# A one-core transformer kernel: norms behind products in the first stage, four tiles a step in a feed forward, and products that nobody reads on TensorE

## The chip, the cores and the metric

The kernel runs on one core of one Trainium2 chip. The metric is the device time of one execution in microseconds (us); lower is better. TensorE is written PE below, its weight loads PEld, VectorE DVE, ScalarE ACT, GpSimd POOL, and the queue that issues most transfers SP.

## What is computed

Tokens x: 4 x 1024 rows of 256 numbers, all in fp32, with a context of 64 rows per batch. Each line adds a block to x, and `ln` is a layer norm without gain:

```python
x = x + softmax(mask(ln(x) @ ctx.T / 16)) @ ctx               # first stage, with the scores of the experts
x = x + balanced_experts(ln(x))                               # 8 experts, each takes 512 rows by score
x = x + heads16(ln(x), ctx); x = x + top1_experts(ln(x))
t = ln(x)                                                     # "layer 2"
z = ln1(t + V_o(t)); z = ln2(z + heads8(z, ctx))
x = x + ln3(z + relu(z @ lin1 + b1) @ lin2 + lin2_b)          # the feed forward of the change
x = x + ternary_product(quantise(ln(x) * gamma + beta))
x = x + heads16(ln(x), ctx); x = x + gated_experts(ln(x))
```

The balanced experts read `n = ln(h) * g0 + b0` with `h = ln(x)` (a norm of a norm), their scores are `n @ centroids`, and their residual is `x + h + experts`.

## The kernel before

A tile is 128 rows (one a partition) by 256 columns; 32 tiles lie in one on-chip buffer `x`. The stages follow one another with a barrier of all engines between two. In a stage each engine has its own program, written out in full: `over_tiles` with `run_lagged` (or `flat`) goes through the tiles and calls every step of the engine with a lag of its own, so (3, weigh) works on the tile three behind the newest one. Each engine does its steps strictly in the order of that list, and waits on semaphores (`wait_ge`, `at_least`) for the others. No planner is involved: the lists of (lag, step) are the order.

`context_attention` (lines 186 to 418) is the first stage. SP loads constants, then x and the mask in 8 chunks, and passes `tiles_loaded` on only after it has issued all 16 transfers (lines 240 to 242). Per tile: DVE statistics (L112, L114) and the normalised `h` (L127), PE turns `h` (L141, `turn_h`), ACT copies it out of PSUM (L146, `copy_h`), PE multiplies with the context (L395), DVE masks and takes the maximum (L305 to L310), ACT the exponential with its sum (L357), DVE divides (L314, L318), PE turns that (L389), ACT copies (L352), PE mixes the context (L403), DVE adds to x (L323). Then two norms one behind the other (`outer`, `inner`): statistics and a pass on DVE each, powers on POOL (L119, L122), gain and shift on POOL (L273, L275), x + h on POOL (L279); PE turns `n`, ACT copies it and keeps it in `rows` (L363), PE multiplies with the centroids (L414), ACT writes the scores (L371). SP stores `rows` for the experts' gathers (L251).

`feed_forward` (lines 1644 to 1801) works on one tile at a time: a norm with gain and shift (DVE L127, POOL L1738, L1740), PE turns it, 16 products of 128x128 by 128 for the 1,024 hidden columns (L1788), relu with bias by ACT (L1770) and DVE (L1687) on half each, 8 products of 256 columns (L1798), and behind that three norms with passes on DVE and POOL (L1694 to L1754) and the peak (L1727) that the quantiser needs. `quantised_product` follows behind a barrier.

fp32 products are two records each in the profile, transposes and bf16 products one.

## Time and profile before

| | |
|---|---|
| median of 3 runs | 2269.39 us (2268.57 to 2273.99) |
| the profiled execution: its time, its span | 2279.7 us, 2278.0 us |
| mean granted PE clock | 0.932 |
| busy: PE, PEld, DVE, ACT, POOL | 1971.2, 1488.6, 1295.6, 708.9, 1028.6 us |
| first stage: span start to the last `rows` kept | 0 to 205 us |
| balanced experts, heads 16 | 209 to 536, 536 to 756 us |
| top-1 routing and experts | 756 to 1112 us |
| layer 2: diagonal part and heads | 1118 to 1325 us |
| feed forward | 1326 to 1610 us |
| quantised product, heads 16, gated experts | 1610 to 2278 us |

The profiled execution is a single one, taken with the profiler on; its rows give starts and durations, and sums are made against its own 2279.7 us. The granted clock is 1.00 where PE has its full clock and 0.50 where it has half.

### The profile page before, as it was taken

The numbers are of one execution on the slowest core, as the hardware profiler recorded it, in microseconds if no ns is written. First come the engines' busy times: TensorE is split into PE (matmuls) and PEld (weight loads), VectorE is DVE, ScalarE is ACT, GpSimd is POOL, SyncE is SP. The second block draws the span as 40 slices with busy tenths as digits, with TensorE's granted clock in tenths as the row PEclk, the third lists the DMA queues.
The fourth block names the chain that finished last, engine by engine and source line by source line (L and its number), as shares of the span: only waits on it lengthen the run. The fifth ranks groups of instructions, "written<-read, shape, count | busy, mean of one in ns | idle before, by whom it ended". The sixth has DMA issues, their size and how long they took to land. (4 is left out here: it accounts for less than half of the span.)

```text
span 2278.0 us, 35312 instructions
## 1 busy us (share of the span) xinstructions
PE 1971.2 (87%) x11838; PEld 1488.6 (65%) x11838; DVE 1295.6 (57%) x3474; ACT 708.9 (31%) x1624; POOL 1028.6 (45%) x1768
## 2 busy tenths in 40 slices
PE   5884499995999869999799989997479997999995
PEld 3552266664888859999678878887168884344442
DVE  5885777503777440000289848998767762454452
ACT  1331122221555612222144521111135542333341
POOL 4885133432333534444178738999212210124335
PEclk9999999997999579999899999999569996999998
DMA  7002032321000258888400000000000000112111
GB/s 269 29 20 106 10 116 68 114 70 33 22 25 8 75 223 324 327 327 332 153 26 27 9 1 1 1 1 1 1 1 2 2 1 9 38 29 49 37 32 44
DMA packets 57984, 168.57 MB, mean 74 GB/s; under 512 B 10125, under 2 KB 36237, under 8 KB 45069
## 3 DMA queue, kind: packets, MB, share of 16 engines
q0 software_dynamic: 18048, 100.42, 12.0%
q1 hardware_dynamic: 39758, 65.90, 9.2%
q8 instruction: 98, 1.61, 0.3%
q14 instruction: 80, 0.66, 0.1%
HBM read 144.27 MB, written 22.02 MB: 73 GB/s over the span
## 5 line engine op out<-in xcount | busy, mean ns | idle before, releaser
L1506 DVE COPY e_res<-banks 128x256 f32<-128x256 f32 x39 | 16.6, 425 | 270.9 <-PE banks L1468 270.9
L567 PEld LDWEIGHTS banks<-h_vbd,h_pT 128*128 128x128 f32 x1280 | 152.8, 191 | 21.8 <-ACT h_pT L710 20.1
L567 PE MATMUL banks<-h_vbd,h_pT 128*128 128x34 f32 (+1 forms) x1280 | 158.1, 277 | 1.5 <-ACT h_pT L710 1.5
L119 POOL TENSOR_TENSOR h_ln_rstd<-h_ln_mv,eps 128x1 f32<-128x1 f32 x64 | 12.1, 190 | 316.3 <-DVE h_ln_mv L114 316.3
L1460 PEld LDWEIGHTS banks<-e_rowsT,e_w 128*128 128x128 f32 x1248 | 147.3, 194 | 6.4 <-DMA e_w<-in_w2b 4.5
L1460 PE MATMUL banks<-e_rowsT,e_w 128*128 128x128 f32 x1248 | 147.6, 277 | 4.1 <-DMA e_w<-in_w2b 4.1
L1468 PE MATMUL banks<-e_w,e_hid 128*128 128x256 f32 x624 | 147.4, 379 | 0.0
L1062 PE MATMUL banks<-ae_w,ae_hid 128*128 128x256 f32 x512 | 123.9, 385 | 0.0
L1788 PEld LDWEIGHTS banks<-ff_hT,sec 128*128 128x128 f32 x1024 | 120.7, 194 | 4.2 <-issue 1.8
L1788 PE MATMUL banks<-ff_hT,sec 128*128 128x128 f32 x1024 | 121.2, 277 | 2.1 <-ACT ff_hid L1770 1.6
L1052 PE MATMUL banks<-ae_rowsT,ae_w 128*128 128x512 f32 x256 | 122.0, 605 | 0.8 <-ACT ae_rowsT L970 0.8
L1468 PEld LDWEIGHTS banks<-e_w,e_hid 128*128 128x128 f32 x624 | 112.6, 190 | 12.1
L146 ACT ACTIVATE h_hT<-banks 128x256 f32<-128x256 f32 x96 | 36.9, 384 | 254.6 <-PE banks L141 254.6
L1798 PE MATMUL banks<-sec,ff_hid 128*128 128x256 f32 x512 | 115.6, 379 | 0.0
L1062 PEld LDWEIGHTS banks<-ae_w,ae_hid 128*128 128x128 f32 x512 | 93.4, 190 | 22.5 <-issue 12.3
L656 DVE TENSOR_REDUCE h_mx<-banks 128x16 f32<-128x1024 f32 (+1 forms) x96 | 100.2, 1044 | 8.7 <-PE banks L545 8.6
L1798 PEld LDWEIGHTS banks<-sec,ff_hid 128*128 128x128 f32 x512 | 94.9, 190 | 11.6
L660 DVE TENSOR_TENSOR h_p<-banks,h_mx 128x1024 f32<-128x1024 f32 (+1 forms) x96 | 100.5, 1047 | 3.3
L710 ACT ACTIVATE h_pT<-banks 128x512 f32<-128x512 f32 x160 | 95.6, 597 | 15.2 <-PE banks L556 15.2
L556 PE MATMUL banks<-sec,h_p 128*128 128x128 f32 x640 | 98.8, 278 | 1.4 <-ACT h_pT L710 1.1
L1495 ACT ACTIVATE e_hid<-banks 128x512 f32<-128x512 f32 x78 | 46.6, 597 | 171.6 <-PE banks L1460 171.6
L975 ACT ACTIVATE ae_hid<-banks,sec 128x512 f32<-128x512 f32 x64 | 44.0, 687 | 165.4 <-PE banks L1052 165.4
(424 smaller groups left out, 4795.5 us busy)
## 6 DMA issues: line engine op xcount, KB each, us to landing
e_w<-in_w1b POOLq DMA_DIRECT2D x39, 1024.0 KB, 5.6
e_w<-in_w2b POOLq DMA_DIRECT2D x39, 1024.0 KB, 7.7
ae_w<-in_w1a SPq DMA_DIRECT2D x8, 1024.0 KB, 5.2
ae_w<-in_w2a SPq DMA_DIRECT2D x8, 1024.0 KB, 7.5
h_got<-expert_results SPq DMA_DIRECT2D x64, 128.0 KB, 2.0
ge_spread<-gates SPq DMA_DIRECT2D x16, 512.0 KB, 6.5
x<-in_x SPq DMA_DIRECT2D x8, 512.0 KB, 6.3
normed_rows<-rows SPq DMA_DIRECT2D x8, 512.0 KB
```

Source lines behind the costliest of these rows:

```text
L556: last = nc.tensor.transpose(p_bank[:, j * P:(j + 1) * P], p[:, at:at + P], ident)
L567: last = nc.tensor.matmul(mix_bank[:, j * W:(j + 1) * W], pT[:, at:at + P], v4[:, t // TPB, j, :], start=True, stop=True)
L656: nc.vector.tensor_reduce(mx[:, :].rearrange("p (g h) -> p g h", g=G), by_head, AX, ALU.max).then_inc(shifted, 1)
L660: nc.vector.tensor_tensor(p[:, q * WIDE:(q + 1) * WIDE].rearrange("p (g h j) -> p g h j", g=G, j=KEYS), by_head, mx[:, :].rearrange("p (g ...
L710: nc.scalar.activation(pT[:, at:at + 512], p_bank[:, :], ACT.Copy).then_inc(p_copied, 1)
L1052: last = nc.tensor.matmul(ps[3 + f % 3][:, :], w1s[:, at:at + P], rowsT[:, c * SHARE:(c + 1) * SHARE], start=(c == 0), stop=(c == DC - 1))
L1062: last = nc.tensor.matmul(ps[6 + a // 2][:, a % 2 * D:(a % 2 + 1) * D], hid[:, f * SHARE + a * P:f * SHARE + (a + 1) * P], w2s[:, (g * FC ...
L1460: last = nc.tensor.matmul(ps[1 + (t * BLOCKS + j) % 3][:, f % PER * P:(f % PER + 1) * P], w1s[:, at:at + P], rowsT[:, q * D + c * P:q * D ...
L1468: last = nc.tensor.matmul(ps[4 + q][:, 0:D], hid[:, f * P:(f + 1) * P], w2s[:, at:at + D], start=(f == 0), stop=(f == FC - 1))
L1495: nc.scalar.activation(hid[:, j * HALF:(j + 1) * HALF], ps[1 + (t * BLOCKS + j) % 3][:, :], ACT.Gelu).then_inc(hid_set, 1)
L1788: last = nc.tensor.matmul(ps[1 + half][:, j * P:(j + 1) * P], lin1[:, c, f * P:(f + 1) * P], hT[:, q * D + c * P:q * D + (c + 1) * P], sta ...
L1798: last = nc.tensor.matmul(ps[3 + q][:, 0:D], hid[:, q * F + f * P:q * F + (f + 1) * P], lin2[:, f, :], start=(f == 0), stop=(f == FC - 1))
```

## The change

First stage. The first norm's mean is taken out of the constants (the context's columns and the weighted centroids have their column means taken off), so PE turns and multiplies x itself, and the factor of the norm is applied to the product by DVE (L340). The scores of the experts come out of the same two products: 8 more columns in each (`columns`, `mixture`), added by DVE (L361) and scaled once at the end. Of the norm of a norm only one pair of statistics is left; POOL makes both factors from it (`find_sum_factors`, five small instructions), and ACT writes `rows` and x in two passes with a factor and an offset (`keep`, L402 and L405). Gain and shift move into the balanced experts' copy on ACT, which reads them from `affine0`, 512 single numbers that SP loads one a partition (`affine2` likewise in layer 2). Tiles start when their chunk has landed. On PE a bf16 product of 512 columns on a constant tile (`keep_busy`, L463) stands three times a tile between the others; its result is not read.

Feed forward. Four tiles form a step: hidden products are 512 columns wide (L1884), relu is ACT's alone, and the second products (L1893) of hidden block f come behind the hidden products of block f+1. Gain and shift of the norm before go into ACT's copy; the norms behind are two passes of DVE each, without the norm-of-norm pass.

The core of the diff ("..." for what is left out):

```diff
+                with nc.allow_non_contiguous_dma(reason="512 numbers, one a partition"):
+                    sp.dma_start(k.affine0[:, :], k.d_rows[0:2 * D].rearrange("(j p) -> p j", p=P)).then_inc(affine_loaded, 16)
                 for c in range(CHUNKS):
-                    each = TILES // CHUNKS
-                    part = slice(c * each * P, (c + 1) * each * P)
-                    sp.dma_start(x[:, c * each * D:(c + 1) * each * D].rearrange("p (t d) -> p t d", d=D),
-                                 k.d_x[part, :].rearrange("(t p) d -> p t d", p=P)).then_inc(chunk_loaded[c], 16)
-                    sp.dma_start(mask[:, c * each * KEYS:(c + 1) * each * KEYS].rearrange("p (t j) -> p t j", j=KEYS),
-                                 k.d_mask[part, :].rearrange("(t p) j -> p t j", p=P)).then_inc(chunk_loaded[c], 16)
-                for c in range(CHUNKS):
-                    sp.wait_ge(chunk_loaded[c], 32)
-                    sp.sem_inc(tiles_loaded, TILES // CHUNKS)
-                sp.dma_start(k.rows[:, :], k.d_rows.partition_broadcast(P)).then_inc(rows_loaded, 16)
-
+                    load(c)
...
+                def find_sum_factors(t, q, _):
+
+                    mean, var = sum_mv[:, 2 * t:2 * t + 1], sum_mv[:, 2 * t + 1:2 * t + 2]
+                    pool.wait_ge(sum_stats, t * 2 + 2)
+                    nc.gpsimd.tensor_scalar(both3[:, 0, t:t + 1], var, LN_EPS, None, ALU.add).then_inc(sum_factors, 1)
+                    nc.gpsimd.tensor_scalar(both3[:, 1, t:t + 1], var, 1.0 + LN_EPS, LN_EPS ** 2, ALU.mult, ALU.add).then_inc(sum_factors, 1)
+                    pool.wait_ge(sum_factors, t * 3 + 2)
+                    nc.gpsimd.tensor_tensor(both3[:, :, t:t + 1], both3[:, :, t:t + 1], k.neghalf.unsqueeze(1).to_broadcast([P, 2, 1]),
+                                            ALU.pow).then_inc(sum_factors, 1)
+                    pool.wait_ge(sum_factors, t * 3 + 3)
+                    nc.gpsimd.tensor_scalar(less3[:, :, t:t + 1], both3[:, :, t:t + 1], mean, -1.0, ALU.mult, ALU.mult).then_inc(sum_set, 1)
+                    nc.gpsimd.tensor_scalar(grow[:, t:t + 1], both3[:, 0, t:t + 1], 1.0, None, ALU.add).then_inc(sum_set, 1)
+                flat([(5, find_sum_factors), (0, find_factor)])
...
-                over_tiles(dve, lambda u: run_lagged(u, [(1, apply), (8, inner_apply), (3, weigh), (2, soften), (0, stats),
-                                                         (6, outer_apply), (5, add), (5, outer_stats)]), 8)
...
+                    nc.vector.tensor_tensor(x[:, cols(t)], ps[6 + q][:, 0:D], x[:, cols(t)], ALU.add).then_inc(added, 1)
+                    dve.wait_ge(soft, t * SOFT + 2)
+                    nc.vector.tensor_tensor(by_expert[:, :, t:t + 1], ps[6 + q][:, D:MIXED].unsqueeze(2),
+                                            rated[:, r * EXPERTS:(r + 1) * EXPERTS].unsqueeze(2), ALU.add).then_inc(score_set, 1)
+                    dve.wait_ge(added, t + 1)
+                    nc.vector.bn_stats(sum_st[:, 6 * q:6 * q + 6], x[:, cols(t)]).then_inc(sum_stats, 1)
+                    dve.wait_ge(sum_stats, t * 2 + 1)
+                    nc.vector.bn_aggr(sum_mv[:, 2 * t:2 * t + 2], sum_st[:, 6 * q:6 * q + 6]).then_inc(sum_stats, 1)
+
+                nc.vector.memset(idle[:, :], 1.0).then_inc(idle_set, 1)
+                centre()
+                flat([(3, weigh), (2, soften), (0, stats), (4, add)])
...
+                    act.wait_ge(sum_set, t * 2 + 2)
+                    nc.scalar.activation(rows[:, cols(t)], x[:, cols(t)], ACT.Identity, scale=both3[:, 1, t:t + 1],
+                                         bias=less3[:, 1, t:t + 1]).then_inc(kept, 1)
+                    act.wait_ge(kept, t + 1)
+                    nc.scalar.activation(x[:, cols(t)], x[:, cols(t)], ACT.Identity, scale=grow[:, t:t + 1],
+                                         bias=less3[:, 0, t:t + 1]).then_inc(grown, 1)
+                flat([(1, copy), (3, copy_attention), (2, exponential), (5, keep)])
...
-                over_tiles(pe, lambda u: run_lagged(u, [(1, turn_h), (4, turn_attention), (1, score), (4, mix),
-                                                        (9, turn_n), (9, rate)]), 9)
+                def keep_busy(t, q, _):
+
+                    nc.tensor.matmul(ps[5][:, :], idle[:, 0:P], idle[:, :], start=True, stop=True)
+                pe.wait_ge(idle_set, 1)
+                flat([(1, score), (0, keep_busy), (3, turn_attention), (0, keep_busy), (0, turn), (0, keep_busy), (3, mix)])
...
-                over_tiles(dve, lambda u: run_lagged(u, [(1, apply), (0, stats), (5, apply_post), (9, inner_apply),
-                                                         (2, hidden), (2, bias), (7, outer_apply), (6, add_x),
-                                                         (6, outer_stats), (10, peak_of), (3, add)]), 10)
...
+                def add_norm(t, q, _):
+                    part = w[:, q * D:(q + 1) * D]
+                    dve.wait_ge(post_stats, t * 2 + 2)
+                    at_least(dve, x_set, t - 1)
+                    nc.vector.scalar_tensor_tensor(part, y[:, cols(t)], mean(post_mv, t), row("g3"), ALU.subtract,
+                                                   ALU.mult).then_inc(gained, 1)
+                    dve.wait_ge(gained, t + 1)
+                    dve.wait_ge(post_set, t + 1)
+                    dve.wait_ge(shifted, t + 1)
+                    nc.vector.scalar_tensor_tensor(x[:, cols(t)], part, one(post_rstd, t), x[:, cols(t)], ALU.mult,
+                                                   ALU.add).then_inc(x_set, 1)
+                    dve.wait_ge(x_set, t + 1)
+                    nc.vector.bn_stats(sum_st[:, 6 * q:6 * q + 6], x[:, cols(t)]).then_inc(sum_stats, 1)
+                    dve.wait_ge(sum_stats, t * 2 + 1)
+                    nc.vector.bn_aggr(both(sum_mv, t), sum_st[:, 6 * q:6 * q + 6]).then_inc(sum_stats, 1)
+
+                def norm_of_norm(t, q, _):
+                    part = v[:, q * D:(q + 1) * D]
+                    dve.wait_ge(sum_stats, t * 2 + 2)
+                    at_least(dve, n_set, t - 1)
+                    nc.vector.scalar_tensor_tensor(part, x[:, cols(t)], mean(sum_mv, t), row("gamma"), ALU.subtract,
+                                                   ALU.mult).then_inc(gained_n, 1)
+                    dve.wait_ge(gained_n, t + 1)
+                    dve.wait_ge(sum_set, t + 1)
+                    nc.vector.scalar_tensor_tensor(y[:, cols(t)], part, one(sum_rstd, t), row("beta"), ALU.mult,
+                                                   ALU.add).then_inc(n_set, 1)
+                    dve.wait_ge(n_set, t + 1)
+                    nc.vector.tensor_reduce(peak[:, t:t + 1], y[:, cols(t)], AX, ALU.max,
                                             apply_absolute_value=True).then_inc(peaked, 1)
-                over_tiles(dve, lambda u: run_lagged(u, [(1, apply), (0, stats), (5, apply_post), (9, inner_apply),
-                                                         (2, hidden), (2, bias), (7, outer_apply), (6, add_x),
-                                                         (6, outer_stats), (10, peak_of), (3, add)]), 10)
+                flat([(AHEAD + 5, add_norm), (AHEAD + 4, add), (0, stats), (AHEAD + 6, norm_of_norm)])
...
+                flat([(AHEAD + 4, find_post_factor), (0, find_factor), (AHEAD + 5, find_sum_factor), (1, scale), (AHEAD, shift)])
...
+                for at in range(1 - AHEAD, TILES):
+                    s, i = at // N, at % N
+                    if at >= 0:
+                        hidden(s, 2 * i)
+                    if 0 <= at + AHEAD - 1 < TILES:
+                        normalise(at + AHEAD - 1)
+                    if at >= 0:
+                        hidden(s, 2 * i + 1)
+                    if 0 <= at + AHEAD - 2 < TILES:
+                        copy(at + AHEAD - 2)
...
+                for t in range(N):
+                    turn(t)
+                for s in range(STEPS - 1):
+                    hidden(s, 0)
+                    hidden(s, 1)
                     for f in range(FC):
-                        if f % HALF == 0:
-                            pe.wait_ge((act_set, dve_set)[f // HALF], t + 1)
-                        last = nc.tensor.matmul(ps[3 + q][:, 0:D], hid[:, q * F + f * P:q * F + (f + 1) * P], lin2[:, f, :],
+                        sums(s, f)
+                        if f + 2 < FC:
+                            hidden(s, f + 2)
+                        if f % 2 == 0:
+                            turn((s + 1) * N + f // 2)
+                s = STEPS - 1
...
```

How the orders move. PE in the middle of the first stage, one tile's round, before:

```order
L389 MATMUL banks<-sec,ca_attn 128x128
L395 MATMUL banks<-sec,ca_hT 128x64 x2
L403 MATMUL banks<-sec,ca_attnT 128x256
L141 MATMUL banks<-sec,ca_n 128x128 x2
L414 MATMUL banks<-sec,ca_nT 128x8 x2
L141 MATMUL banks<-sec,ca_h 128x128 x2
```

and now (`ca_xT` is x turned, `ca_prob` the weights, `ca_idle` the constant tile):

```order
L445 MATMUL banks<-ca_columns,ca_xT 128x72 x2
L463 MATMUL banks<-ca_idle 128x512
L454 MATMUL banks<-sec,ca_prob 64x128
L463 MATMUL banks<-ca_idle 128x512
L436 MATMUL banks<-sec,x 128x128 x2
L463 MATMUL banks<-ca_idle 128x512
L459 MATMUL banks<-ca_mixture,ca_attnT 128x264
```

The round has one copy of a turned tile to wait for instead of two, and three products on the constant tile. ACT at the same place, one round before:

```order
L363 ACTIVATE rows<-ca_n 128x256
L146 ACTIVATE ca_nT<-banks 128x256
L371 ACTIVATE scores<-banks 128x8
L146 ACTIVATE ca_hT<-banks 128x256
L352 ACTIVATE ca_attnT<-banks 64x128
L357 ACTIVATE ca_prob,ca_total<-ca_logit,ca_negmax 128x64
```

and now:

```order
L386 ACTIVATE ca_xT<-banks 128x256
L398 ACTIVATE ca_attnT<-banks 64x128
L392 ACTIVATE ca_prob,ca_total<-ca_logit,ca_negmax 128x64
L402 ACTIVATE rows<-x,ca_less,ca_both 128x256
L405 ACTIVATE x<-x,ca_less,ca_grow 128x256
```

The copy that the next score needs stands behind the two passes of `keep`. PE in the middle of the feed forward, one tile before:

```order
L141 MATMUL banks<-sec,ff_h 128x128 x2
L1798 MATMUL banks<-sec,ff_hid 128x256 x8
L1788 MATMUL banks<-ff_hT,sec 128x128 x16
```

and now, about half of a tile's share of a step of four:

```order
L1893 MATMUL banks<-sec,ff_hid 128x256 x4
L1884 MATMUL banks<-sec 128x512 x2
L1875 MATMUL banks<-sec 128x128 x2
L1893 MATMUL banks<-sec,ff_hid 128x256 x4
L1884 MATMUL banks<-sec 128x512 x2
```

A turned tile (L1875) now serves the next step, and the sums of a hidden block stand behind the next block's products.

## Rows read from the trace of the kernel before

**Rows 1.** Busy time of the engines in two stretches (PE, PEld, DVE, ACT, POOL, PE clock, DMA).
```profile
56.00:120.00 64.00, 53.94 (x176) 35.34 (x174) 55.94 (x185) 20.92 (x82) 55.80 (x119) 1.00 0.07 25
...
1342.00:1580.00 238.00, 224.53 (x1511) 207.51 (x1510) 203.95 (x567) 43.69 (x154) 207.48 (x387) 1.00 0.00 1
```

**Rows 2.** Timeline, start of the first stage (start, length, engine, what, [idle before <-releaser]).
```profile
6.63 0.23 DVE L289 CAST ident<-sec 128x128 bf16<-128x128 f32 x1 [5.38 <-DMA sec<-in_sec]
...
18.72 0.43 DVE L112 BATCH_NORM_STATS2 ca_ln_st<-x 128x6 f32<-128x256 f32 x1 [11.86 <-SPq L242]
...
22.08 1.11 PE L395 MATMUL banks<-sec,ca_hT 128*128 128x64 f32 x4 [0.47 <-ACT ca_hT L146]
```

**Rows 3.** Timeline, one round of the first stage on PE and ACT.
```profile
100.37 0.69 PE L141 MATMUL banks<-sec,ca_n 128*128 128x128 f32 x2
...
101.59 1.02 PE L414 MATMUL banks<-sec,ca_nT 128*128 128x8 f32 x4 [0.53 <-ACT ca_nT L146]
...
102.92 0.42 PE L389 MATMUL banks<-sec,ca_attn 128*128 128x128 f32 x1
103.22 0.38 ACT L146 ACTIVATE ca_hT<-banks 128x256 f32<-128x256 f32 x1 [0.40 <-PE banks L141]
103.50 0.26 ACT L352 ACTIVATE ca_attnT<-banks 64x128 f32<-64x128 f32 x1
...
103.66 1.11 PE L395 MATMUL banks<-sec,ca_hT 128*128 128x64 f32 x4 [0.32 <-ACT ca_hT L146]
...
103.93 0.35 ACT L357 ACTIVATE ca_prob<-ca_logit,ca_negmax 128x64 f32<-128x64 f32 x1 [0.17 <-DVE ca_negmax L310]
104.19 0.19 ACT L357 ACTIVATION_READ_ACCUMULATOR ca_prob<-ca_logit,ca_negmax 128x1 f32 x1
...
104.28 0.40 ACT L363 ACTIVATE rows<-ca_n 128x256 f32<-128x256 f32 x1
...
105.85 0.69 PE L141 MATMUL banks<-sec,ca_n 128*128 128x128 f32 x2
```

**Rows 4.** Timeline, the last tile kept in the first stage.
```profile
205.08 0.41 ACT L363 ACTIVATE rows<-ca_n 128x256 f32<-128x256 f32 x1
```

**Rows 5.** Groups by line on ACT: a pass with a factor and an offset (count | busy, mean ns).
```profile
L1349 ACT ACTIVATE r_rows<-x,r_offset,r_rstd 128x256 f32<-128x256 f32 x32 | 19.1, 596 | 8.5 <-POOL r_offset L1336 8.2
```

**Rows 6.** Timeline, 512-column products at full clock (balanced experts).
```profile
330.70 3.67 PE L1052 MATMUL banks<-ae_rowsT,ae_w 128*128 128x512 f32 x8
```

**Rows 7.** Timeline, 512-column products at half clock (gated experts).
```profile
1903.08 3.75 PE L2080 MATMUL banks<-ge_hT,secA 128*128 128x512 f32 x4 [0.87 <-ACT ge_encT L2192]
```

**Rows 8.** Busy time and PE clock: a rise, and a fall in the gated experts.
```profile
1908.00:1912.00 4.00, 3.31 (x4) 0.84 (x3) 0.00 (x0) 0.65 (x1) 0.00 (x0) 0.62 0.00 0
...
2240.00:2252.00 12.00, 8.01 (x16) 3.49 (x15) 3.37 (x11) 2.90 (x5) 9.88 (x14) 0.73 0.00 0
```

**Rows 9.** The same view, the quantised product.
```profile
1610.00:1665.00 55.00, 32.34 (x135) 10.83 (x136) 42.97 (x135) 12.29 (x32) 0.00 (x0) 0.50 0.00 0
```

**Rows 10.** Timeline of the feed forward: first products, one tile, last products, last peak.
```profile
1326.25 0.43 DVE L112 BATCH_NORM_STATS2 ff_pre_st<-y 128x6 f32<-128x256 f32 x1 [0.90 <-PEq L162]
...
1331.06 5.31 PE L1788 MATMUL banks<-ff_hT,sec 128*128 128x128 f32 x32 [0.47 <-ACT ff_hT L146]
...
1458.00 3.62 PE L1798 MATMUL banks<-sec,ff_hid 128*128 128x256 f32 x16
...
1577.71 7.07 PE L1798 MATMUL banks<-sec,ff_hid 128*128 128x256 f32 x32
...
1609.19 0.42 DVE L1727 TENSOR_REDUCE peak<-y 128x1 f32<-128x256 f32 x1 [1.06 <-POOL y L1754]
```

**Rows 11.** One line: a DVE pass with two on-chip inputs (ns: least, median, most).
```profile
L1166 DVE SCALAR_TENSOR_TENSOR x<-h_got,gate,x x32: 471/950/954, 1130.4 to 1288.2; 128x256 f32<-128x256 f32 x32
```

**Rows 12.** Groups by line on POOL: a power, and a gain on 256 columns.
```profile
L1738 POOL TENSOR_TENSOR ff_h<-ff_h,rows 128x256 f32<-128x256 f32 x32 | 25.1, 783 | 21.4 <-DVE ff_h L127 21.4
...
L122 POOL TENSOR_TENSOR ff_pre_rstd<-ff_pre_rstd,neghalf 128x1 f32<-128x1 f32 x32 | 17.6, 548 | 2.5
```

More of the change, by code:

```diff
@@ new lines, in hidden @@
+                def hidden(s, f):
+                    if f == 0:
+                        pe.wait_ge(copied, (s + 1) * N * DC)
+                    at_least(pe, hid_set, s * FC + f - 2 if f > 2 else s * FC)
+                    for c in range(DC):
+                        at = (s % 2 * DC + c) * WIDE
+                        last = nc.tensor.matmul(ps[1 + f % 3][:, :], lin1[:, c, f * P:(f + 1) * P], hT[:, at:at + WIDE],
+                                                start=(c == 0), stop=(c == DC - 1))
+                    last.then_inc(hid_made, 1)
```

524 lines of the change are left out of this document (284 added, 240 removed).

## The prediction

> **What bounds the kernel now.** I read the busy time by stretches first, then the timeline of the two rewritten stages. Everything else runs the same program behind a barrier, so what these two stages save is saved by the whole; only the ends of the two stages matter, not their engines' shares.
>
> In the first stage no engine is full: between 56 and 120 us DVE is busy 55.9 of 64 us and PE 53.9 [rows 1]. The round of a tile is 5.48 us (100.37 to 105.85), and it is closed by PE waiting for ACT twice: PE turns `n` at 100.37 and cannot start the product L414 before ACT has copied it, at 101.59 (idle 0.53 <-ACT); it turns `h`, ACT copies it at 103.22, and L395 starts at 103.66 (idle 0.32 <-ACT) [rows 3]. PE is in order, so everything between adds up. The products run at half clock: the 128x128 transpose takes 0.42 us here. The view prints a granted clock of 1.00 for this stretch [rows 1], and the durations contradict it. Nothing is recorded before the clock's first change, I take it, so durations decide. The first scores start at 22.08 because DVE waits 11.86 us for SP, until 18.72, although the constants are there at 6.63 [rows 2]. The last tile is kept at 205.08 [rows 4].
>
> In the feed forward PE is busy 224.5 of 238 us, with DVE at 204.0 and POOL at 207.5 close behind [rows 1]. First hidden product at 1331.06, last product ends at 1577.71 + 7.07 = 1584.8, so 253.7 us for 32 tiles, 7.93 a tile; the last peak ends at 1609.19 + 0.42 = 1609.6 [rows 10]. A tail of 24.8 us is DVE and POOL alone.
>
> **First stage, start.** SP no longer holds the tiles back, but the program in front grows: 512 single numbers are loaded ahead of the chunks, and PE makes the constants (32 records, at half clock about 0.24 us each where they are short: L395's four take 1.11 [rows 3], so about 8 us with DVE between them). The bounds are 6.63, the constants' landing, plus 4 (nothing but PE's last sixteen records) and today's 22.08. I take the first score at 16: nearest to 6.63 + 8 with some 1.5 us for the small transfer, for which no row has a price (0 to 5 us).
>
> **First stage, the round.** PE, DVE and ACT each do less, so the question is what loop closes the round. PE's order is score, idle product, turned weights (L454), idle product, turned x, idle product, mix. ACT's is copy, copy of the weights, exponential, two passes of `keep`. The turned weights stand behind the score, the score behind ACT's copy, and that behind the two passes and the exponential of the round before, which stand behind the copy of the weights turned before. Along it:
> - PE done to ACT's copy of the weights: 102.92 + 0.42 to 103.50, 0.16; the copy 0.26; exponential to `keep` 103.93 to 104.28, 0.35 [rows 3].
> - two passes of 0.596 [rows 5], the second waiting for the first: 1.25.
> - copy of x 0.38, to PE 0.06 [rows 3].
> - PE: the four records of the score, then an idle product, then the turned weights. At half clock 1.04 + 0.43 + 0.42. The 1.04 and 0.42 are L395's and L389's [rows 3]; a bf16 pass of 512 columns is half of an fp32 record of them, 3.75 / 4 / 2 = 0.47 with the end of the group in it [rows 7], so 0.43. At full clock half of each (0.52, 0.21, 0.24), since eight such records take 3.67 [rows 6].
>
> Sum: 2.46 on ACT, and 1.89 or 0.97 on PE: **4.35 us at half clock, 3.43 at full clock.** DVE had 55.9 / 64 x 5.48 = 4.8 us a tile in 17 instructions; 14 are left, three passes over 256 columns are gone, and POOL has no wide instruction left to slow it. Below 3.9 even in proportion, so it fits. POOL: three powers of 0.55 before [rows 12], two now, hidden. `keep` waits for POOL's factors, which come from a tile one lag earlier; they are in time as long as add and the statistics (about 1 us) and POOL's five small instructions (about 1.7 us) fit in a round.
>
> **The clock.** Whether the idle products raise it I judge by busy time. In a half-clock round PE would stream 0.43 x 3, and with the rest some 3.3 of 4.35 us, 75%; at full clock 1.65 of 3.43, 48%. In the gated experts the clock rose in a stretch in which PE was busy 3.31 of 4 us, groups of 3.75 us with 0.87 idle between; it fell where PE was busy 8.01 of 12 us [rows 7, 8]. In the quantised product it never rose, at 32.3 of 55 us [rows 9]. So the new stage lies above the point where it rose and, once up, below where it fell. I expect it up for part of the time and take **3.8 us**, between the two ends.
>
> The Trainium skill (TensorE: Matmul & The Clock Gate, Part 4: PE-mode transpose) says that transposes do not count as activity for the clock. By it the three transposes of a round add nothing to what the idle products give, and the stage would tend to the half-clock sum, 4.35 a round.
>
> Score of the last tile at 16 + 31 x 3.8 = 133.8, and 6.5 us of latency to its `keep` (mask, exponential, turn, mix, statistics, factors, one round and a half). The first five rounds have no passes of `keep` in them: less 3. 137.3 against 205.1: **67.8 us saved**. The two DVE instructions at the end (256 columns each, below 1 us) lie beside SP's last store.
>
> **Balanced experts.** 16 copies get a factor and an offset. Two stand before the first product: about 0.1 us each. Nothing. **Layer 2**: 512 single numbers stand between SP's row loads; those are rings of four with a large load in the same place already. 0 to 2 us; I take 1.
>
> **Feed forward, start.** PE needs four turned tiles. POOL makes a factor (a power of 0.55 [rows 12] and two small instructions beside it, by estimate 0.2 each with gaps: 1.1) and gain and shift of the tile before (2 x 0.78 [rows 12]) in turn, and ACT copies tile 3 only after it has normalised tile 4: 1326.25 [rows 10] + 0.85 (two statistics at 0.43) + 5 x 1.1 + 3 x 1.55 + about 1.5 = 1338.8. That is 7.7 us later than today.
>
> **Feed forward, the step.** Four tiles: hidden products 32 records of 512 columns, 4 x 3.67 less three ends of 0.17: 14.1; second products 4 x 3.62 = 14.5 [rows 6, 10]; eight transposes, 0.9. 29.5, so 7.4 a tile. Wider products gain nothing by themselves. What goes is PE's wait for the turned tile and POOL's gain and shift on PE's path. ACT's relu is 0.69 of each 1.8 us of hidden products, hidden. 1338.8 + 3 (half clock at first, as today) + 8 x 29.5 + 1 = 1578.8, 6.0 earlier than today.
>
> **Feed forward, tail.** The last four tiles' sums end 3.6 us apart and DVE follows at about 4 to 4.5 a tile. Behind the last product remain add and statistics 1.0, power, two passes and statistics 1.6, power, two passes and peak 1.4, with POOL twice 0.9: 5.8, plus about 3 behind: 1588, against 1609.6. **21 us saved**, of which I keep 20 for waits that I have not counted.
>
> **Sum.** 67.8 + 20 - 1 = 86.8, less 1 for small terms: 86. The profiled execution stands at 2279.7, so 2193.7; it lies 10.3 above the median, and by the median the forecast is 2269.4 - 86 = **2183**.
>
> **The rivals.**
> - *Clock at half throughout* (the idle products do not raise it). For it: the count above is near the rows on both sides, and the quantised product stayed down. Against: 75% lies with the rise. Round 4.35: 31 x 0.55 = 17 less saved, 2200. Chance 0.20. The page named above gives this time.
> - *DVE sets the feed forward's pace.* Four passes with two on-chip inputs a tile cost 0.47 alone and 0.95 at the median beside POOL [rows 11]; with three pairs of statistics (1.8), add and peak (0.8) DVE needs 4.5 or 6.4 us a tile, and with waits for POOL inside (4 times about 0.3) up to 7.6, against 7.4 on PE. Then 8.0 a tile: 32 x 0.6 = 19 lost, 2202. Chance 0.12. The Trainium skill (GPSIMD Engine Reference, Specifications) names the cause: GpSimd shares its memory interface with such VectorE instructions; the trace agrees, 0.47 against 0.95.
> - *Slower than before: POOL in the loop.* ACT's `keep` of a tile waits for POOL's factors of the same tile. If DVE's add comes so late that add, statistics (1.0), POOL (1.7) and mix (1.0) stand in the same loop, the round is 4.35 + 3.7 = 8.0 and the stage ends at 16 + 31 x 8.0 + 3 = 267, 62 later: 2270 + 62 - 20 = 2311. It decides from a round of 6.6. Against: add has lag 4, `keep` lag 5, so a whole round lies between. Chance 0.02.
> - *Nothing measurable*: the two stages' gains lost elsewhere; a barrier stands between, so 0.01.
>
> **How the numbers follow.** My forecast's case has 0.65. Its own range is the round, 3.43 to 4.1 (12 more, 9 less), and the feed forward's 13 to 27: 2165 to 2199. To take in the two rivals on the same side, and both together with a late start (22 instead of 16), the range goes to 2214; at the fast end to 2162. Faster by more than 0.3% 0.97, within it 0.01, slower 0.02; 0.3%, some 7 us, is about what a measurement of this kernel can tell from no change.
>
> **What would show it.** In the changed profile: the first score product at 16; rounds of 3.4 to 4.4 us with ACT's copy of x right behind `keep` and PE idle <-ACT before the score; L454 at 0.27 us (full clock) or 0.42; the last `rows` at about 137; L1884's first at 1338.8 less the shift, steps of 29.5 us, and 9 us from the last product to the last peak. Wrong: rounds with DVE or POOL without gaps; ACT waiting for POOL before L402; PE waiting in the middle of a step.

## The result and the profile after

| | before | after |
|---|---|---|
| median | 2270.8 us (2268.6 to 2274.0, 4 runs) | 2157.5 us (2155.5 to 2159.6, 4 runs) |
| the profiled execution: its time, its span | 2279.7, 2278.0 us | 2158.4, 2156.7 us |
| mean granted PE clock | 0.932 | 0.915 |
| busy: PE, PEld, DVE, ACT, POOL | 1971, 1489, 1296, 709, 1029 us | 1896, 1372, 1146, 756, 881 us |

The ratio is 0.950 (95% interval 0.9484 to 0.9517): 113 us faster. The forecast was 2183 (2162 to 2214), so the direction held and the size did not: 2157.5 lies 4.5 us below the range, and the saving is 113 us where 86 were expected.

Both traces read at the same places of the program (starts of instructions, us; the last column is how much earlier the place comes):

| place | before | after | earlier |
|---|---|---|---|
| first expert weights issued (first stage done) | 209.41 | 122.84 | 86.6 |
| results of the balanced experts fetched | 536.14 | 450.87 | 85.3 |
| first rows of the routing stored | 760.65 | 676.24 | 84.4 |
| results of the top-1 experts fetched | 1118.69 | 1034.64 | 84.1 |
| first statistics of the feed forward | 1326.25 | 1242.79 | 83.5 |
| last peak of the feed forward | 1609.19 | 1493.52 | 115.7 |
| first load of the gated experts | 1878.94 | 1761.95 | 117.0 |
| end | 2278.0 | 2156.7 | 121.3 |

The two rewritten stages give 86.6 and 32.2 us (67.8 and 20 were forecast), and 3.1 us are lost in the stages between them (1 was forecast). The last 5.6 us belong to stages with the same code in both: the profiled execution of before lies 9 us above its median, that of after 1 us, and the gated experts alone took 399.1 us in one and 394.8 in the other.

The round of a tile in the first stage, on PE and ACT, in the profile after (timeline; compare [rows 3]):

```profile
59.74 0.67 PE L445 MATMUL banks<-ca_columns,ca_xT 128*128 128x72 f32 x4 [0.80 <-ACT ca_xT L386]
...
60.24 0.38 PE L463 MATMUL banks<-ca_idle 128*128 128x512 bf16 x1
...
60.46 0.27 PE L454 MATMUL banks<-sec,ca_prob 128*64 128x128 f32 x1
...
60.77 0.27 ACT L398 ACTIVATE ca_attnT<-banks 64x128 f32<-64x128 f32 x1 [1.08 <-PE banks L454]
...
60.94 0.34 ACT L392 ACTIVATE ca_prob<-ca_logit,ca_negmax 128x64 f32<-128x64 f32 x1
...
61.27 0.59 ACT L402 ACTIVATE rows<-x,ca_less,ca_both 128x256 f32<-128x256 f32 x1
...
61.89 0.60 ACT L405 ACTIVATE x<-x,ca_less,ca_grow 128x256 f32<-128x256 f32 x1
...
62.40 0.36 ACT L386 ACTIVATE ca_xT<-banks 128x256 f32<-128x256 f32 x1
...
62.81 0.67 PE L445 MATMUL banks<-ca_columns,ca_xT 128*128 128x72 f32 x4 [0.79 <-ACT ca_xT L386]
```

One score starts 3.07 us behind the other, and the loop is the one that the prediction names: score, turned weights, ACT's copy, exponential, two passes of `keep`, copy of x, score. The products run at full clock: the turned weights have 0.27 us, and the next product starts 0.22 us after an idle one, where it starts 0.43 us after it at half clock (15.41 to 16.27 us for two of them in this trace). The ends and starts of the stage, and the moment at which the clock rose:

```profile
14.52 1.10 PE L445 MATMUL banks<-ca_columns,ca_xT 128*128 128x72 f32 x4
...
19.57 0.63 PE L463 MATMUL banks<-ca_idle 128*128 128x512 bf16 x1
...
21.65 0.38 PE L463 MATMUL banks<-ca_idle 128*128 128x512 bf16 x1
...
108.93 0.67 PE L445 MATMUL banks<-ca_columns,ca_xT 128*128 128x72 f32 x4 [0.80 <-ACT ca_xT L386]
...
118.32 0.60 ACT L402 ACTIVATE rows<-x,ca_less,ca_both 128x256 f32<-128x256 f32 x1 [0.68 <-POOL ca_grow L290]
```

The same idle product takes 0.63 us in the record at 19.57 and 0.38 at 21.65, while the view by stretches prints 1.00 for the time before. So that view does not show the half clock ahead of the first recorded change, as in [rows 1], and durations decide here too. The feed forward after, by stretch and in the timeline (compare [rows 1, 10]):

```profile
1258.00:1480.00 222.00, 221.22 (x797) 145.61 (x796) 124.87 (x330) 77.43 (x147) 142.99 (x277) 0.99 0.00 1
```

```profile
1242.79 0.42 DVE L1746 BATCH_NORM_STATS2 ff_st<-y 128x6 f32<-128x256 f32 x1
...
1255.11 5.49 PE L1884 MATMUL banks<-sec 128*128 128x512 f32 x6 [1.88 <-ACT sec L1846]
...
1350.04 0.38 PE L1875 MATMUL banks<-sec 128*128 128x128 f32 x2
...
1378.47 0.38 PE L1875 MATMUL banks<-sec 128*128 128x128 f32 x2
...
1475.76 9.88 PE L1918 MATMUL banks<-sec,ff_hid 128*128 128x256 f32 x45
...
1493.52 0.42 DVE L1787 TENSOR_REDUCE peak<-y 128x1 f32<-128x256 f32 x1
```

PE is busy 99.6% of the stretch against 94% before, and DVE falls from 86% to 56%. From the first statistics the first hidden product comes after 12.3 us (4.8 before), the last product ends after another 230.5 (253.7), and the last peak ends 8.3 us behind it (24.8).

### The profile page after: what moved, and what is told of

Same layout as the page of the kernel before. It is cut to its first block and busy times, and to the rows that moved or that the text cites. A ratio compares the mean times of both kernels' runs of the same rounds, so it can differ in the third digit from the quotient of the medians.

```text
span 2156.7 us, 32695 instructions
## 1 busy us (share of the span) xinstructions
PE 1895.5 (88%) x11002; PEld 1371.6 (64%) x11002; DVE 1146.1 (53%) x3113; ACT 755.9 (35%) x1593; POOL 880.5 (41%) x1544
## 5 line engine op out<-in xcount | busy, mean ns | idle before, releaser
L1884 PE MATMUL banks<-sec 128*128 128x512 f32 x256 | 120.8, 604 | 1.9 <-ACT sec L1846 1.9
L1111 PEld LDWEIGHTS banks<-ae_w,ae_hid 128*128 128x128 f32 x512 | 93.4, 190 | 22.5 <-issue 12.3
L1893 PE MATMUL banks<-sec,ff_hid 128*128 128x256 f32 x448 | 105.9, 379 | 0.0
L1893 PEld LDWEIGHTS banks<-sec,ff_hid 128*128 128x128 f32 x448 | 82.9, 190 | 22.1 <-issue 13.4
L764 ACT ACTIVATE h_p<-h_p 128x1024 f32<-128x1024 f32 (+1 forms) x96 | 88.2, 919 | 2.5 <-DVE h_p L708 2.5
```

The costliest lines, as they stand in the source:

```text
L764: nc.scalar.activation(p[:, at], p[:, at], ACT.Exp, scale=hd ** -0.5).then_inc(exped, 1)
L1111: last = nc.tensor.matmul(ps[6 + a // 2][:, a % 2 * D:(a % 2 + 1) * D], hid[:, f * SHARE + a * P:f * SHARE + (a + 1) * P], w2s[:, (g * FC ...
L1884: last = nc.tensor.matmul(ps[1 + f % 3][:, :], lin1[:, c, f * P:(f + 1) * P], hT[:, at:at + WIDE], start=(c == 0), stop=(c == DC - 1))
L1893: last = nc.tensor.matmul(result_bank(s, a), hid[:, f * WIDE + a * P:f * WIDE + (a + 1) * P], lin2[:, f, :], start=(f == 0 and a % 2 == 0) ...
```

## The experiments

Each ran beside the kernel before, on the same chip; ratios are to it, and the changed kernel stands at 0.950. "Stage" is the time at which the first expert weights are issued (122.8 us in the changed kernel).

Two things limit these comparisons. The changed kernel was not run again beside the experiments, and the kernel before had medians from 2268.2 to 2276.8 us in the five groups of runs, so a ratio that differs from 0.950 by 0.003 or 0.004 says little by itself. And five profiles have the same code in the first stage (the changed kernel, the first stage alone, narrow products, late `scale`, last step): the clock rose between 17 and 46 us in them, and the stage ended between 121.2 and 129.8. So where the clock rises, the rounds behind the rise compare two versions better than the end of the stage does.

**Without idle products.** The order of PE is `[(1, score), (3, turn_attention), (0, turn), (3, mix)]`.

> Edit: the three products on the constant tile are gone from the changed kernel's first stage, nothing else. The changed kernel runs that stage at full clock in rounds of 3.07 us. Theory A (the idle products hold the clock up): without them the clock stays at half, the score and the turned weights cost twice their time and one idle product of 0.22 us less stands in the loop: 3.07 - 0.22 + 0.8 = 3.65 us a round, first stage 18 us longer, about 2175 us. Theory B (the clock is up because the round is short and PE dense anyway, the idle products only cost): rounds of 2.85 us at full clock, 7 us shorter, about 2151 us.

2162.8 us, ratio 0.951 (0.949 to 0.953). The clock stays at half and the round is 3.43 us, from 61.12 to 64.54:

```profile
61.12 1.13 PE L445 MATMUL banks<-ca_columns,ca_xT 128*128 128x72 f32 x4 [0.48 <-ACT ca_xT L386]
62.04 0.42 PE L454 MATMUL banks<-sec,ca_prob 128*64 128x128 f32 x1
...
64.54 1.13 PE L445 MATMUL banks<-ca_columns,ca_xT 128*128 128x72 f32 x4 [0.48 <-ACT ca_xT L386]
```

Theory A holds in kind: the idle products raise the clock. Its price is less than said: 0.36 us a round, not 0.58. The stage ends at 130.4, 7.6 later, and the whole cannot be told from the changed kernel. So of the 2.41 us that a round lost (5.48 to 3.07), 2.05 come from the shorter chain, and 0.36 are what is left of the full clock after the 0.22 us of the idle product in the loop.

**ACT's copy ahead of `keep`.**

```diff
-                flat([(1, copy), (3, copy_attention), (2, exponential), (5, keep)])
+                flat([(3, copy_attention), (2, exponential), (0, copy), (5, keep)])
```

> Edit: ACT copies the turned x (L386) ahead of the two passes of `keep` instead of behind them. Theory A (the loop score, turned weights, exponential, keep, copy of x on ACT closes the round at 3.07 us): the loop loses the two passes, 1.13 us, and DVE (2.63 us busy a tile) closes the round next: 2.7 to 2.8 us, 31 rounds save 8 to 11 us, about 2148 us. Theory B (DVE and POOL, with their waits for each other, already set 3.07 and ACT only follows): rounds of 3.0 to 3.1, no change in time, ACT idle elsewhere.

2150.1 us, ratio 0.945 (0.943 to 0.948); stage at 114.7, 8.1 earlier, rounds of 2.77. Theory A, but what closes the round next is not DVE. ACT now waits for POOL, whose instructions follow each other with 0.1 us or less between, from one L286 to the next in 2.76 us:

```profile
63.65 0.60 ACT L402 ACTIVATE rows<-x,ca_less,ca_both 128x256 f32<-128x256 f32 x1 [0.82 <-POOL ca_grow L290]
```

```profile
62.30 0.73 POOL L286 TENSOR_TENSOR ca_both<-ca_both,neghalf 128x2 f32<-128x2 f32 x1
63.14 0.27 POOL L289 TENSOR_SCALAR ca_less<-ca_both,ca_sum_mv 128x2 f32<-128x2 f32 x1
63.36 0.25 POOL L290 TENSOR_SCALAR ca_grow<-ca_both 128x1 f32<-128x1 f32 x1
63.59 0.18 POOL L275 TENSOR_TENSOR ca_rstd<-ca_mv,eps 128x1 f32<-128x1 f32 x1
63.84 0.56 POOL L277 TENSOR_TENSOR ca_rstd<-ca_rstd,neghalf 128x1 f32<-128x1 f32 x1
64.48 0.22 POOL L283 TENSOR_SCALAR ca_both<-ca_sum_mv 128x1 f32<-128x1 f32 x1
64.79 0.19 POOL L284 TENSOR_SCALAR ca_both<-ca_sum_mv 128x1 f32<-128x1 f32 x1
65.06 0.73 POOL L286 TENSOR_TENSOR ca_both<-ca_both,neghalf 128x2 f32<-128x2 f32 x1
```

**First stage alone.** `feed_forward` is that of before, word for word.

> Edit: the changed kernel with the feed forward of before. Theory A (two separate gains behind a barrier): the time is the changed kernel's plus what its feed forward saves, 31.6 us by the two traces (last peak minus start of the stage): 2186 to 2192 us. Theory B (part of the 31.6 us belongs to the single profiled execution of before, which lay 9 us above its median): 2180 us or less. Theory C (the feed forward of before gains from a clock state that the new first stage leaves): the same 2180 or less, but with its stage shorter than 283 us in the trace.

2195.1 us, ratio 0.965 (0.963 to 0.967). By the ratios the feed forward is worth 0.0152 x 2271 = 34.5 us (some 6 us either way by the two intervals), against 32.2 in the traces, and its stage takes 283.3 us from the first statistics to the last peak's end, as before (283.4). Theory A: two separate gains.

**Narrow hidden products.**

```diff
-                    for c in range(DC):
-                        at = (s % 2 * DC + c) * WIDE
-                        last = nc.tensor.matmul(ps[1 + f % 3][:, :], lin1[:, c, f * P:(f + 1) * P], hT[:, at:at + WIDE],
+                    for a in range(N):
+                        for c in range(DC):
+                            at = (s % 2 * DC + c) * WIDE + a * P
+                            last = nc.tensor.matmul(ps[1 + f % 3][:, a * P:(a + 1) * P], lin1[:, c, f * P:(f + 1) * P],
```

> Edit: the hidden products of the changed feed forward in four pieces of 128 columns instead of one of 512, with a weight load for each. Theory A (wide products gain nothing by themselves; the pace of 7.20 us a tile against 7.93 comes from PE never waiting for a turned tile): weight loads stay hidden, steps of 28.8 to 29.3 us, at most 4 us more in all. Theory B (the four-fold fewer weight loads are the gain): 7.9 us a tile again, 20 us more, about 2178 us.

2159.4 us, ratio 0.949 (0.947 to 0.950); the stage is 4.3 us longer in the trace. Sixteen records of 128 columns take the place of four of 512 at 0.07 us more:

```profile
1360.99 1.95 PE L1885 MATMUL banks<-sec 128*128 128x128 f32 x16
```

against 1.88. Theory A: of the 23 us by which the products of the stage became shorter (253.7 to 230.5), the width and the weight loads are 4.3. That the rest is PE's waits for the turned tile is read from the two traces (busy 94% and 99.6%); no run tests it by itself.

**Transposes as idle products.**

```diff
-                    nc.tensor.matmul(ps[5][:, :], idle[:, 0:P], idle[:, :], start=True, stop=True)
+                    nc.tensor.transpose(ps[5][:, 0:P], k.ident, k.ident)
```

> Edit: the three idle products of a round are transposes of a constant 128x128 fp32 tile instead of bf16 products of 512 columns; the 128-column transpose took 0.21 us at full clock and 0.42 at half, about what the idle product takes. Theory A (for the clock a transpose is work like any other): full clock from about 21 us, rounds of 3.07 us, the changed kernel's time. Theory B (the rule of the Trainium skill, TensorE: Matmul & The Clock Gate, Part 4: transposes do not count): the clock stays at half as without idle products, 3.43 us a round plus the one transpose that stands between score and turned weights, 3.64: 18 us more in the first stage.

2172.2 us, ratio 0.954 (0.952 to 0.955). Half clock to the end of the stage, 3.64 us from score to score, stage at 139.2:

```profile
62.85 1.13 PE L445 MATMUL banks<-ca_columns,ca_xT 128*128 128x72 f32 x4
63.77 0.42 PE L463 MATMUL banks<-sec 128*128 128x128 f32 x1
63.98 0.42 PE L454 MATMUL banks<-sec,ca_prob 128*64 128x128 f32 x1
...
66.49 1.13 PE L445 MATMUL banks<-ca_columns,ca_xT 128*128 128x72 f32 x4
```

```profile
60.00:84.00 24.00, 23.68 (x82) 16.52 (x81) 17.22 (x82) 13.09 (x41) 15.75 (x46) 1.00 0.06 23
```

PE is busy 23.68 of 24 us and its clock never rises. Theory B, the round to the hundredth. The Trainium skill (TensorE: Matmul & The Clock Gate, Part 4: PE-mode transpose) says that transposes do not count for the clock; this trace agrees. The swap is less even than the expectation says: a transpose holds the next product back 0.21 us at half clock (63.77 to 63.98), the bf16 product 0.43, and type and width change too. So the run shows that these transposes did not raise the clock with PE all but full; that it is for being transposes rests on that page.

**Idle products in the kernel before.**

```diff
+                def keep_busy(t, q, _):
+                    nc.tensor.matmul(ps[4][:, :], idle[:, 0:P], idle[:, :], start=True, stop=True)
-                over_tiles(pe, lambda u: run_lagged(u, [(1, turn_h), (4, turn_attention), (1, score), (4, mix),
-                                                        (9, turn_n), (9, rate)]), 9)
+                over_tiles(pe, lambda u: run_lagged(u, [(1, turn_h), (0, keep_busy), (4, turn_attention), (1, score), (4, mix), (0, keep_busy),
+                                                        (9, turn_n), (0, keep_busy), (9, rate)]), 9)
```

> Edit: the kernel before, with three idle products a tile in its first stage (after the turned h, after the mix, and after the turned n) and nothing else. Theory A (idle products raise the clock there too): products take half their time, PE no longer closes the round of 5.48 us, DVE with 4.8 us of work a tile does: 4.9 to 5.1 us a round, 12 to 18 us saved, about 2260 us against 2275 of before. Theory B (PE in the old stage keeps half clock, and the idle products only add 1.3 us to an engine that works 4.6 of 5.48 us): 6 us or more a round, 15 to 25 us lost.

2281.8 us against 2276.8, ratio 1.002 (1.001 to 1.004); the stage ends 7.8 us later. Neither theory alone. In the profiled execution the clock rose at 32 us and fell at 42 (0.93 granted between 41 and 42 us, 0.50 behind), after DVE had come behind and PE had waited 1.42 us for it; then it stayed at half with PE busy 23.58 of 24 us, in rounds of 5.84:

```profile
32.92 0.38 PE L420 MATMUL banks<-ca_idle 128*128 128x512 bf16 x1
...
39.43 0.44 PE L141 MATMUL banks<-sec,ca_h 128*128 128x128 f32 x2 [1.42 <-DVE ca_h L127]
...
43.38 0.69 PE L141 MATMUL banks<-sec,ca_h 128*128 128x128 f32 x2 [0.93 <-DVE ca_h L127]
43.86 0.63 PE L420 MATMUL banks<-ca_idle 128*128 128x512 bf16 x1
```

```profile
60.00:84.00 24.00, 23.58 (x75) 14.21 (x74) 20.00 (x67) 7.91 (x30) 19.05 (x41) 0.50 0.06 22
```

Here the idle products bought ten microseconds of full clock and were work on the engine that closes the round for the rest of the stage. The mean granted clock was 0.88 in eight of the ten executions and 0.93 in two, whose times (2278.5 and 2288.4 us) lie among the others; what the clock did in those two was not traced.

**`scale` two tiles later.** In the feed forward POOL's list has `(3, scale)` for `(1, scale)`.

> Edit: in the changed feed forward POOL's gain and shift of a tile (`scale`, 1.5 us) stands three tiles behind the factor instead of one, so two of the four before PE's first hidden product fall behind it. Theory A (the start of the feed forward is closed by POOL's factor and scale in turn, 2.63 us a tile): first hidden product 3 us earlier after the stage's first statistics (12.3 us now), whole stage 3 us shorter. Theory B (ACT or the transposes close the start): nothing. In the steps POOL works 2.6 of 7.2 us a tile, so nothing else moves by either.

2152.9 us, ratio 0.944 (0.942 to 0.947). The first statistics are at 1240.56, the first hidden product 9.4 us behind (12.3 in the changed kernel), and the stage is 3.2 us shorter. Theory A. The ratio alone would make it 13 us, which the stage does not bear out; the profiled execution as a whole is 5.6 us below that of the changed kernel.

```profile
1249.93 6.05 PE L1884 MATMUL banks<-sec 128*128 128x512 f32 x8 [0.90 <-ACT sec L1846]
```

**Last step like the others.** The tile-by-tile order of the last four tiles (L1911 to L1920) is gone, and the loop over steps takes them too.

> Edit: the last four tiles of the changed feed forward go like the others (sums of a hidden block right behind the next block's products, all four tiles done at once), where the change orders the last step tile by tile. Theory A (the shorter tail, 8.3 us behind the last product against 24.8, comes from that order): DVE has three more tiles to go behind the last product at 3.9 us each, less about 1 us that PE saves: 9 to 12 us more in all. Theory B (it comes from norms that need two passes on DVE and none on POOL): the tail stays within 3 us of 8.3.

2170.3 us, ratio 0.952 (0.951 to 0.954). Last product's end at 1487.8, last peak's at 1505.6:

```profile
1484.15 3.62 PE L1893 MATMUL banks<-sec,ff_hid 128*128 128x256 f32 x16
```

```profile
1505.15 0.42 DVE L1787 TENSOR_REDUCE peak<-y 128x1 f32<-128x256 f32 x1
```

A tail of 17.8 us where the change has 8.3 and before had 24.8: of the 16.5 us that the tail lost, 9.5 come from the order, and 7 are left for the shorter norms. Theory A has the larger part. The stage is 8.4 us longer. The profiled execution is 13.4 us longer as a whole, since its first stage, whose code is the changed kernel's, ended 7 us later than there: its clock rose at 45 us and not at 21, and until then its rounds were 4.15 us, with PE never idle:

```profile
37.04 1.13 PE L445 MATMUL banks<-ca_columns,ca_xT 128*128 128x72 f32 x4
...
41.20 1.13 PE L445 MATMUL banks<-ca_columns,ca_xT 128*128 128x72 f32 x4
...
45.73 0.38 PE L463 MATMUL banks<-ca_idle 128*128 128x512 bf16 x1
```

```profile
24.00:32.00 8.00, 8.00 (x25) 4.48 (x24) 5.19 (x25) 2.41 (x9) 4.75 (x14) 1.00 0.97 411
```

**Copy early, no idle products.** The edits of the first two experiments together.

> Edit: ACT's copy of the turned x ahead of `keep` as in e2_copy_early (2.77 us a round at full clock, DVE without gaps), and the idle products gone as in e1_no_idle (half clock, 3.43 us with the copy behind `keep`). Theory A (idle products are worth something only while PE stands in the loop that closes the round): at half clock PE's own work without waits is 2.87 us a tile (the first rounds of e1_no_idle), so 2.87 to 2.95 us a round, 3 to 6 us more than e2_copy_early in the first stage. Theory B (half clock costs as much as there, 0.36 us a round or more): 3.13 us, 11 us more.

2146.8 us, ratio 0.944 (0.943 to 0.946): half clock, and 2.87 us a round, which is PE without a wait.

```profile
60.81 1.13 PE L445 MATMUL banks<-ca_columns,ca_xT 128*128 128x72 f32 x4
...
63.68 1.13 PE L445 MATMUL banks<-ca_columns,ca_xT 128*128 128x72 f32 x4
```

The stage ends at 115.5, 0.8 us later than with idle products. Theory A, by less than the 3 to 6 us that it said: with the copy in its place they are worth next to nothing. PE is never idle here either, and the clock stays at half to the end of the stage.

**Copy early and `scale` late.**

> Edit: e2_copy_early and e7_scale_late together, no other change. The stages lie apart behind barriers: first stage 8.1 us shorter and feed forward 3.2 us shorter than in the changed kernel, ratio to before 0.945 or a little less, about 2150 us on this chip. The rival: the two gains do not add, since the unchanged stages start at another phase of the clock, which in the traces so far moved them by up to 4 us: 2146 to 2158.

2141.6 us, ratio 0.942 (0.941 to 0.944); stage at 113.0, feed forward 247.6 us (251.1 in the changed kernel). The gains add: 9.9 and 3.5 us against the changed kernel, where each alone had 8.1 and 3.2. The rounds are those of the early copy; the clock rose at 19 us here and at 22 there.

**Three orders.** Beside these, L342 goes to ACT, and 40 products `nc.tensor.matmul(ps[7][:, 0:P], k.ident16[:, :], k.ident16[:, :])` stand between PE's four transposes at the start of the feed forward.

> Edit: e10_both_orders, and DVE's copy of the eight scores of a tile (L342) goes to ACT, and PE runs 40 products of 128 bf16 columns that nobody reads between the four transposes at the start of the feed forward. Theory A (DVE closes the round of 2.77 us): it loses 0.15 us and a wait, rounds of 2.55 to 2.65, 4 to 6 us; the feed forward's first products run at full clock from the start instead of after 4 us, 2 us. Theory B (ACT, with 2.2 us a tile and its waits, closes it next or the clock does not rise in 10 us): no gain over e10_both_orders.

2144.3 us, ratio 0.944 (0.942 to 0.946): not told from the one before. The rounds stayed at 2.77, ACT waiting 0.72 us for POOL's last factor in each (L291 in this version). Neither theory of the first stage: POOL closes it. The feed forward is 2.0 us shorter, as said.

**All idle products before `mix`.**

```diff
-                flat([(1, score), (0, keep_busy), (3, turn_attention), (0, keep_busy), (0, turn), (0, keep_busy), (3, mix)])
+                flat([(1, score), (3, turn_attention), (0, turn), (0, keep_busy), (0, keep_busy), (0, keep_busy), (3, mix)])
```

> Edit: in the changed kernel all three idle products of a round stand right before `mix`, where PE waits for ACT's copy of the turned weights, none between score and turned weights. Theory A (the idle product there is in the loop, and only there): rounds of 2.85 us in place of 3.07 at full clock, 6 to 7 us saved in the first stage. Theory B (three in a row reach past the wait and delay mix, whose result DVE needs): 3.0 us or more, no gain.

2144.6 us, ratio 0.943 (0.941 to 0.945); rounds of 2.86, stage at 114.5. Theory A: one idle product stood in the loop and cost its 0.22 us each round. Behind the first five the rounds make up 5.5 of the 8.3 us.

**One factor from POOL to ACT.**

```diff
-                    nc.gpsimd.tensor_scalar(grow[:, t:t + 1], both3[:, 0, t:t + 1], 1.0, None, ALU.add).then_inc(sum_set, 1)
+                    nc.scalar.activation(grow[:, t:t + 1], both3[:, 0, t:t + 1], ACT.Identity, bias=k.ones[:, 0:1]).then_inc(grow_set, 1)
```

This stands on top of the early copy and the late `scale`.

> Edit: e10_both_orders, and the factor plus one of a tile (L290, 0.25 us on POOL) is made by ACT at the head of `keep`. Theory A (POOL, whose instructions follow each other in e10_both_orders with only 0.1 us between them, closes the round of 2.77 us): 2.55 to 2.6 us, 5 to 6 us saved in the first stage. Theory B (DVE closes it, at 2.6 us busy a tile and its waits): 2.75 to 2.8 us, nothing saved, and ACT's 0.2 us more does not show.

2135.8 us, ratio 0.941 (0.940 to 0.943). Rounds of 2.59, in every fourth 2.79 (the one in which DVE tests the mask of a chunk, L326), 2.66 in the mean; stage 3.5 us earlier than without this move, at 109.5. Theory A, a little less than said.

**Four orders.** The three orders and this move.

> Edit: e11_three_orders with the same move of L290 to ACT, so DVE and POOL both lose one instruction a tile and ACT (2.2 us busy a tile in e11) gets both. Theory A (POOL closed the round, DVE stood next): 2.5 to 2.55 us a round, 1 to 3 us less in the first stage than e13_grow_on_act, and 2 us less in the feed forward. Theory B (ACT becomes the bound with about 2.4 us and its waits): 2.6 us or more.

2132.1 us, ratio 0.940 (0.938 to 0.942), the lowest median, though its interval overlaps that of the one before: some 23 us below the changed kernel by the ratios, 2 of them from the start of the feed forward (245.6 us for the stage), whose first hidden products run at full clock. Rounds of 2.65, as in the one before, and the stage ends at 109.4: the number of Theory B. ACT has 2.4 us of work of its own in a round, with waits for DVE and POOL between; which of the three closes it stays open.

## Why the prediction was wrong

- **Where it failed: the round of the first stage.** 3.8 us were taken, between 3.43 and 4.35; measured 3.07. From the first to the last score 94.4 us passed, where 31 x 3.8 less 3 = 114.8 were forecast. These 20.4 us are more than the whole 18.8 us by which the stage's saving (86.6) passed the forecast one (67.8). The 0.73 us of a round have two sources of the same size.
- **First source: whole durations laid end to end, 0.36 us.** The full-clock sum was 3.43. ACT starts the next instruction before the end that the record shows: the copy of the weights has 0.27 us and the exponential starts 0.17 behind it, the second pass has 0.60 and the copy of x starts 0.51 behind. The Trainium skill has this (ScalarE: Activation LUTs, What ACT_TABLE_LOAD costs): ACTIVATEs back to back overlap by about 93 ns; these rows agree, 0.10 and 0.09. From the start of ACT's copy of the weights to the next score are 62.81 - 60.77 = 2.04 us, with 0.04 from PE to that copy 2.08, where 2.46 were summed: of these 0.38 us, 0.12 are the step from PE to the copy (0.16 in the sum), and 0.26 such overlaps. PE's part was right, 0.99 against 0.97.
- **Second source: the clock, 0.37 us.** It was taken as up for part of the time, and it was up in all but the first rounds, so the full-clock sum belonged in the middle of the range and not at its end. The comparison that led to 3.8 did not come out of its own rows: PE busy 3.3 of 4.35 us is 75%, and the row in which the clock rose has 3.31 of 4, 83% [rows 8]. And the 3.3 us were short. PE's own work of a round at half clock is 4.15 us (2.87 without idle products, and three at 0.43), so that before the rise PE had no wait at all: 8.00 of 8 us in the profile of the last step.
- **The half-clock sum** of 4.35 was near 4.15, but by luck. That round is PE without a wait and not the loop through ACT, which with ACT's part as measured would be 1.89 + 2.08 = 3.97. The order of the rivals was right in that the clock decides between 3.1 and 4.2 in this order of ACT.
- **The Trainium skill's rule** about transposes agrees with the trace, but its consequence was drawn wrongly: it does not make the stage fall back to half clock, since the idle products are real products.
- **Start and end of the stage.** First score at 14.5 against 16, 1.5 us earlier; last `keep` 9.4 us behind the last score against 6.5, 2.9 later.
- **Between the stages** 1 us was forecast for layer 2 and nothing for the balanced experts; 3.1 us were lost, 1.3 of them in the balanced experts. Why stays open.
- **The feed forward's start** was right to 0.2 us (12.3 against 12.5), and POOL's two kinds of work in turn, 2.63 us a tile, was the cause.
- **Its step** was mis-sized: 28.4 us measured, 29.5 forecast. The four sums of a step were priced at 3.62 [rows 10] with the end of the group, which counts once in a chain of products and not in each group: 3.45 is the pace. Over eight steps this (0.7 us a step) and the same error in the hidden products (0.4) make 9 us. From the first hidden product to the last product's end 240 us were forecast and 230.5 measured.
- **Its tail** was 8.3 against 9.2. The sum gave 21.6 us, of which 1.6 were kept back for uncounted waits that did not come; so the stage gave 32.2 us instead of 20.
- **DVE as the feed forward's bound** did not come near: its four passes with two on-chip inputs take 0.52, 0.48, 0.60 and 0.55 us in the mean, not the 0.95 of [rows 11]. POOL has only three wide instructions a tile beside them, which is the likely reason; no run tests it.
- **The range.** It held the two stages' errors on the slow side and 21 us on the fast side, and both stages erred to the same side: whole durations added up in both, and the clock on top in the first.

## What to carry to other kernels

Count an engine's whole work of a round at either clock before judging whether it will wait. Price a chain on one engine, or a run of products, by the distance from start to start of the records of before, not by adding their durations: the tail of each record overlaps the next. When a loop of engines is cut, list the engines that stand behind it with their whole cycle, small instructions and the gaps between them included; here POOL with 2.3 us of small instructions a tile closed the round, not DVE with 2.6 us of work. Products that nobody reads were worth 0.36 us a round in one order of this stage and nothing in a better one; they cost their time where they stand in the loop, and in the stage before, where DVE could not follow, they lost 7.8 us. Moving one copy gave more and made them unnecessary.

## What the runs showed of the hardware

- Transposes as idle products, with PE busy 23.68 of 24 us, left TensorE at half clock to the end of the stage, where bf16 products of 512 columns in the same places were followed by the rise. PE full with no idle products at all (the early copy without them, rounds of 2.87 us) stayed at half as well.
- The moment of the rise is not fixed by the program: the same first stage rose at 17, 19, 21, 29 and 45 us in five profiles, and in the one of the late `scale` it rose at 19, fell for about two rounds near 30, and rose again at 40.
- A clock that is lost can stay lost with PE full: the kernel before with idle products ran at half from 42 us to the end of the stage, 98% busy between 60 and 84 us.
- Stages with the same code differ from profile to profile: the gated experts took 399.1, 394.8 and 389.9 us in three, at mean granted clocks of 0.92, 0.94 and 0.95. So differences of a few us between whole runs say less than the stage in the trace.
